# Key exponentials placed beside the context products, and the output weight split by ScalarE and VectorE

**Profiler page.** How to read it: one execution, slowest core, us unless ns; L and a number is a source line. 1 busy time by engine, 2 the same in 40 slices (tenths; PEclk the granted TensorE clock), 3 DMA queues, 4 the chain that set the end, 5 groups by cost and what they waited for, 6 DMA issues and landing times.

```text
span 1140.5 us, 16195 instructions
## 1 busy us (share of the span) xinstructions
PE 1083.6 (95%) x6032; PEld 886.2 (78%) x6032; DVE 704.3 (62%) x1530; ACT 363.2 (32%) x670; POOL 149.6 (13%) x145
## 2 busy tenths in 40 slices
PE   7999899999999999999899999999999999999995
PEld 6776898988777777776898887777777888787753
DVE  6567576479676567466666469675563215834586
ACT  2435466425311211136466515221310012011231
POOL 3430202000000000300202000000000803200027
PEclk9999899999999999999999999999999999999998
DMA  5400101003312112000101003211156201100001
GB/s 194 184 39 1 38 1 38 1 5 93 91 49 65 56 47 79 1 1 1 39 1 39 2 5 111 74 52 60 56 194 233 90 20 38 35 1 1 1 10 64
DMA packets 34653, 60.15 MB, mean 53 GB/s; under 512 B 19440, under 2 KB 20400, under 8 KB 33936
## 3 DMA queue, kind: packets, MB, share of 16 engines
q1 hardware_dynamic: 12688, 41.21, 11.1%
q10 hardware_dynamic: 21888, 17.87, 4.9%
HBM read 48.59 MB, written 10.49 MB: 52 GB/s over the span
## 4 chain that ended last, share of the span: by engine, by line
PE 78%; DVE 10%; ACT 5%; issue 4%; POOL 2%; DMA 1%; ACTq 0%; POOLq 0%; DVEq 0%
PE ps_a L529 10%; PE ps_a L531 10%; PE ps_a L530 10%; PE ps_v L529 9%; PE ps_v L530 8%; PE ps_v L531 8%; PE ps_v L747 5%; PE ps_a L911 5%; PE ps_a L550 3%; PE ps_a L673 2%; PE ps_v L758 2%; ACT work L1100 2%; DVE expk L1598 2%; ACT expk L1061 1%; PE ps_v L627 1%
## 5 line engine op out<-in xcount | busy, mean ns | idle before, releaser
L529 PE MATMUL ps_a<-ht_hi,w_hi 128*128 128x512 f32 x488 | 192.6, 395 | 2.6 <-DVE w_lo L1864 0.9
L531 PE MATMUL ps_a<-ht_hi,w_lo 128*128 128x512 f32 x488 | 190.1, 390 | 0.0
L530 PE MATMUL ps_a<-ht_lo,w_hi 128*128 128x512 f32 x488 | 190.0, 389 | 0.0
L1007 ACT ACTIVATE work<-ps_a,col_sb 128x512 f32<-128x512 f32 x96 | 66.4, 718 | 206.9 <-PE ps_a L531 142.8
L529 PEld LDWEIGHTS ps_a<-ht_hi,w_hi 128*128 128x128 f32 x488 | 91.6, 188 | 25.6 <-DVE headmask_r L1563 1.3
L1717 DVE TENSOR_TENSOR xm<-ps_v,xm 128x512 f32<-128x512 f32 x80 | 55.2, 690 | 85.9 <-PE ps_v L531 85.4
L531 PEld LDWEIGHTS ps_a<-ht_hi,w_lo 128*128 128x128 f32 x488 | 91.6, 188 | 19.6
L530 PEld LDWEIGHTS ps_a<-ht_lo,w_hi 128*128 128x128 f32 x488 | 91.7, 188 | 18.9
L529 PE MATMUL ps_v<-w_hi,f_hi 128*128 128x512 f32 x256 | 101.7, 397 | 0.0
L531 PE MATMUL ps_v<-w_hi,f_lo 128*128 128x512 f32 x256 | 99.7, 389 | 0.0
L530 PE MATMUL ps_v<-w_lo,f_hi 128*128 128x512 f32 x256 | 99.6, 389 | 0.0
(11 more groups left out here) (247 smaller groups left out, 2011.7 us busy)
## 6 DMA issues: line engine op xcount, KB each, us to landing
stage<-wstream SPq DMA_DIRECT2D x62, 512.0 KB, 3.7
adj_d<-adj_win ACTq DMA_DIRECT2D x16, 256.0 KB, 2.8
adj<-adj_d ACTq DMA_DIRECT2D x2, 2048.0 KB, 12.1
xt_d<-xt_hi SPq DMA_DIRECT2D x2, 1024.0 KB, 6.1
xt_d<-xt_lo SPq DMA_DIRECT2D x1, 2048.0 KB, 12.3
ht_hi<-xt_d ACTq DMA_DIRECT2D x1, 2048.0 KB, 7.8
ht_lo<-xt_d ACTq DMA_DIRECT2D x1, 2048.0 KB, 12.5
x_again<-x ACTq DMA_DIRECT2D x8, 256.0 KB, 9.1
```

What stands on the lines that cost most here:

```text
L529: nc.tensor.matmul(ps, left[0], right[0], start=first, stop=False)
L530: nc.tensor.matmul(ps, left[0], right[1], start=False, stop=False)
L531: return nc.tensor.matmul(ps, left[1], right[0], start=False, stop=last)
L1007: nc.scalar.activation(work[:, n % 4, :], psA[:, i % BANKS, :], func, **how).then_inc(a_empty, 1)
```

**Starting point.**

| what | value |
|---|---|
| median of three runs | 1140.31 us |
| profiled execution, its time / its span | 1142.38 / 1140.5 us |
| TensorE busy | 1083.6 us, 95% of the span |
| VectorE, ScalarE, GpSimd busy | 704.3, 363.2, 149.6 us |
| chain that ended last | TensorE 78%, VectorE 10%, ScalarE 5%, issue 4%, GpSimd 2% |
| attention with its context products, second layer | 549 to 650 us of the span |
| first tile of the output product, second layer | 654.99 to 657.84 us |
| deviations of tiles 0 to 3, second layer | 668.36 to 669.76 us on GpSimd |
| the same in the first layer | product from 229.09 us, deviations 242.43 to 243.84 us |
| weight piece of 128x1024, high part on ScalarE / low part on VectorE | 1.05 / 1.22 us |

**Computes.**

```python
def _softmax_kernel(x, proj, is_query):            # x: heads x rows x 64, proj: 256 x 64
    dd = einsum('bhnd,md->bhnm', x * dh ** -0.25, proj)
    diag = 0.5 * sum(x * x, -1) * dh ** -0.5
    stab = max(dd, -1) if is_query else max(dd, (-1, -2))
    return ratio * (exp(dd - diag[..., None] - stab) + 1e-4)
...
qp, kp = _softmax_kernel(q, proj[l], True), _softmax_kernel(k, proj[l], False)
ctx = einsum('bhnm,bhnd->bhmd', kp, v)
attn = einsum('bhnm,bhmd,bhn->bhnd', qp, ctx, d_inv)
x = x + (attn @ Wo[l] + bo[l])
h2 = _layernorm(x, ln2_s[l], ln2_b[l])
ff = gelu(h2 @ W1[l] + b1[l]) @ W2[l] + b2[l]
```

**Modification.** ScalarE takes 14 of a next pair's 16 key exponentials at the start of step 2, ahead of that step's query exponentials, and the other two at the end of step 3; before, it took 6, 5 and 5 at the ends of steps 2, 3 and 0. GpSimd no longer splits slot 3; ScalarE writes its high part at the end of step 14 of 16, VectorE its low part behind the maxima of step 15. GpSimd splits slot 4 when the first output tile's product is done, and no longer right after the last key maximum; its deviations still come behind that.

```diff
+BESIDE_CONTEXT = 14
...
                 for g in range(STEPS):
                     pair, s = divmod(g, NT // 2)
+                    if s == 2 and pair + 1 < NH // 2:
+                        exp_k(pair + 1, 0, BESIDE_CONTEXT)
                     for j in range(2):
...
                         take_turned(g - 1)
-                    for j in range(2):
-                        part_ = 2 * ((s + 2) % 4) + j
-                        if part_ < 6 and NT // 2 <= g + 2 <= STEPS + 1 and g + 2 < 4 * (NH // 2):
-                            exp_k((g + 2) // 4, (2 * NT * part_ + 5) // 6, (2 * NT * (part_ + 1) + 5) // 6)
+                    if s == 3 and pair + 1 < NH // 2:
+                        exp_k(pair + 1, BESIDE_CONTEXT, 2 * NT)
+                    if g == STEPS - 2:
+                        high_weight(L * MIX_SLOTS + 3, slot_number(3))
                 take_turned(STEPS - 1)
...
-                    if pair == 0:
-                        load(3, ("a", QK_ORDER[-1]))
...
+                pool.wait_ge(v_full, v0 + (MIX_V[("wo", 0)] + 1))
                 load(4, ("a", QK_ORDER[-1]))
                 both_halves(L * 4, LN_MIX)
...
+                def low_weight(s, slot):
+                    for j in range(PIECES):
+                        hi, lo = (w[:, slot, 2 * j:2 * j + 2, :].rearrange("p a b -> p (a b)") for w in (Whi, Wlo))
+                        dve.wait_ge(w_high, s * PIECES + (j + 1))
+                        nc.vector.tensor_tensor(lo, stage[:, j, :], hi.bitcast(f32), ALU.subtract).then_inc(w_split, 1)
...
                     if what == "ddq" and s == 2 and pair + 1 < NH // 2:
                         k_bias(pair + 1)
+                    if what == "ddq" and g == STEPS - 1:
+                        low_weight(L * MIX_SLOTS + 3, slot_number(3))
```

**Forecast.** In attention TensorE is close to full and waits for ScalarE's query exponentials. 10 us saved against 8.4 to 11.4 returned means no change that matters: 1139 us, 8 in 10 between 1131 and 1147.

**Effect.** The edit saved 0.56% of the run time.

The changed kernel takes 1133.94 us, the median of ten runs (1132.67 to 1138.26); the kernel before took 1139.43 us in ten runs (1137.12 to 1144.35). The ratio is 0.9944 with a 95% interval of 0.9926 to 0.9963: faster, by about half a per cent (5.5 us between the medians).

A forecast was written before the change was run, and what follows sets the result against it.

The forecast's parts named there:

- the other ends that it named: Whole kernel: 1152 us if exponentials start late, outlast each context product by 1 us and deviations wait longer; otherwise 1132 us.
- the issue time ahead of GpSimd's first low part: GpSimd's split of slot 4: 7.27 us of its 14.2 us is issue time behind a partition reduction, assumed to recur.
- the faster of these ends: Whole kernel: 1132 us if the issue time does not recur at the later split of slot 4.
- Fourteen exponentials fit beside a context product: ScalarE, attention: fourteen key exponentials take about 5.8 us and fit its about 10 us idle, if the key maximum arrives early.
- About 10 us saved by the exponentials: Attention, both layers: TensorE's waits for query exponentials, 5.1 us in the first and 5.0 in the second, should go.
- the first layer's longest wait, 2.5 us: First layer's attention start: wait put before any exponential that moves, so left out of the saving, leaving 5.1 us.
- The late split of slot 4 returns 3.2 us a layer, and up to 1.5 for the clock: After attention: later deviations start the transposes about 3.2 us later, 6.4 us over both layers; lower clock up to 1.5 each.
- The forecast's own ends for the deviations: GpSimd's deviations: ended at 669.76 us before, would end near 673.4 us behind the later split of slot 4.
- High and low parts on ScalarE and VectorE: End of attention: ScalarE's high parts, 2.1 us, charged 1 us a layer; VectorE's low parts hide behind attention products.

**Why the prediction was right, and which terms were off.**

The forecast was no change that matters, 1139 us with a range of 1131 to 1147; measured were 1133.9 us, about half a per cent faster. It held in kind: most of what the key exponentials save in attention is given back behind it by GpSimd's later split. Its figure was 5 us high, because a second saving was put at nothing. Neither of the other ends that it named came about: the fourteen exponentials did not outlast the context products, and the issue time ahead of GpSimd's first low part recurred (6.97 and 6.89 us). That the time came nearer to the faster of these ends, 1132 us, than to 1139 is chance, as its reason did not occur.

**The main cause.** The kernel is faster because the key exponentials left the path on which TensorE waited for query exponentials, and that works because GpSimd no longer splits a weight ahead of the next key maximum. With the exponentials put back in their old places and all else changed, the kernel took 1142.65 us, 8.7 more. With the output weight's split put back on GpSimd and all else changed, it took 1155.37 us, 21.4 more. The exponentials moved alone, with GpSimd as before, took 1142.74 us against 1140.05 for the kernel before. So moving the exponentials pays only with the split out of the way. The rest of the change does not pay alone either: with the exponentials in their old places, the split's removal took 4.6 us out of the stretches from first to last context product, and GpSimd's later split put 6.9 us between the last context product and the transposes of the normalised tiles (two layers, against the kernel before). What the removal does for the exponentials stands in GpSimd's key maximum for the second pair, in the kernel before:

```profile
556.66 0.37 POOL L1366 PARTITION_ALL_REDUCE kall<-kmax  x1 [7.09 <-issue]
```

It came 6.9 us after the first context product had begun (549.74 us). In the changed kernel it came at 542.47 us, as that product began (542.45).

**Fourteen exponentials fit beside a context product: held.** About 5.8 us were forecast, 5.70 measured, done 0.49 to 0.87 us before ScalarE's next input was ready. The forecast tied this to an early key maximum, and priced the exponentials outlasting a context product at 1 us each. A late maximum costs far more: with the split back on GpSimd it came at 565.6 us, as the last context product ended, and the first pair of each layer lost 10.4 and 9.1 us against the changed kernel.

**About 10 us saved by the exponentials: held; a second saving was put at nothing.** With the exponentials back in their old places, five waits of together 5.1 us a layer returned, first to last context product took 4.9 and 5.0 us longer than in the changed kernel, and the kernel took 8.7 us more. The term that failed is the first layer's longest wait, 2.5 us, which the forecast set aside as belonging to the start of attention; the second layer's, 2.7 us, was cut off by the window that was read, from 549 us. Counted from 536 us, the second layer of the kernel before shows it:

```profile
PE ps_a L646 <- ACT work L1100: 7.7, 6, 2.7
```

These two waits do lie ahead of the exponentials that move, but the other part of the change shortened them. TensorE's waits on this line fell from 7.6 and 7.7 us to 1.4 and 1.4, by 12.5. In the kernel before, the longest wait came from VectorE, whose bias instruction of 128x2 elements took 2.20 us while GpSimd wrote a low part, as VectorE's timeline of the kernel before shows:

```profile
543.14 0.19 DVE L1580 COPY ndiag<-ps_v 128x32 f32<-128x32 f32 x1
543.25 0.68 DVE L1692 TENSOR_REDUCE qmax<-ps_a 128x2 f32<-128x512 f32 x1
543.96 2.20 DVE L1695 SCALAR_TENSOR_TENSOR qbias<-qmax,ndiag 128x2 f32<-128x2 f32 x1
```

GpSimd's low part ran from 543.79 to 546.14 us there. In the changed kernel, with that split gone, the instruction takes 0.16 us:

```profile
538.66 0.16 DVE L1705 SCALAR_TENSOR_TENSOR qbias<-qmax,ndiag 128x2 f32<-128x2 f32 x1
```

The wait is 1.4 us, and the clock after it stays up: in 119.8 to 130 us of the span it was 0.75 before and 1.00 after. From first to last context product the profiled executions differ by 8.6 and 5.9 us, 14.5 in all: 9.9 us go with the place of the exponentials, and 4.6 with the split's removal.

The Trainium skill, "SBUF — State Buffer", section "Who interferes with whom", says: "A DVE instruction with two SBUF inputs contends with a GpSimd instruction that reads SBUF". The trace agrees: the bias instruction has two SBUF inputs and took 2.20 us, while the residual add, which has one input in PSUM, stayed at 0.69 us beside a low part of 2.39 us in the run that began the split of slot 4 earlier.

**The late split of slot 4 returns 3.2 us a layer, and up to 1.5 for the clock: held.** The wait of the transposes went from 0.61 us to 3.97 and 3.77, by 3.4 and 3.2, and the transposes themselves took 3.68 and 3.42 us in place of 1.97, in stretches where the granted clock was 0.54 and 0.64. The forecast's own ends for the deviations, 673.4 and 669.76 us, differ by 3.6 us and not by the 3.2 that it used. With that split begun as soon as VectorE had split the output weight, and nothing else altered, the kernel took 1124.4 us: the late start costs 8 us by the profiled executions and 9.5 by the medians, about as much as the exponentials bring.

**High and low parts on ScalarE and VectorE: nearly hidden, as forecast.** One us a layer was charged. In the second layer, the last context product to the first output product took 24.55 us after (617.82 to 642.37) and 23.97 before (631.02 to 654.99): 0.6 us. In the first layer it took 24.5 us after and 25.1 before.

So the profiled executions show 14.5 us saved from first to last context product and 6.5 us lost in the other stretches, 8.0 in all, where the medians differ by 5.5; the forecast had 10 saved and 8.4 to 11.4 returned. Two expectations of the runs fell short as well: 1135 to 1138 us for the exponentials alone (measured 1142.74), and 1142 to 1146 for the split back on GpSimd (measured 1155.37). Both had the loss in the first pair of each layer too small. From its first context product to the next pair's, the granted clock was 0.81 and 0.87 with the exponentials alone and 0.81 and 0.86 with the split back, where the changed kernel had 1.00, and TensorE waited 2.0 to 5.0 us there for the late exponentials.

What stays open: no run takes VectorE's held-up instruction away and leaves the late key maximum, or the other way round. The first layer of the run with the split back comes close to it: TensorE's wait ahead of the context products was 1.17 us, no longer than in the changed kernel, and the pair still lost 10.4 us behind the late exponentials. In the second layer that first wait was 2.77 us and the later one 5.04. So the late key maximum is the larger cost, but the shares of the 21.4 us were not measured apart.

**What to carry to other kernels.**

Work moved into an engine's idle time is hidden only if its inputs are there when the idle time starts: look for what produces them, and for what is queued ahead of that producer. A job put off to clear one stage lands in front of the next thing on the same engine's queue; here a split of 14 us, moved off attention, held up an instruction of 1.06 us that TensorE needed, and beginning the split earlier won 8 to 9.5 us. When a wait is set aside as out of reach, read first which instruction ran long just ahead of it, and beside what.

**What the runs showed of the hardware.**

- **GpSimd pays about 7 us each time it goes from a partition reduction to a two-input instruction, or back.** The first low part behind a reduction stood 6.7 to 7.7 us in issue time in every run, with its data there; the second did not. A reduction of the second pair behind a low part stood 6.9 to 7.3 us; reductions that follow each other started within 0.4 us of their input. It cost the kernel before a late key maximum, and it makes a split of 7 us one of 14. The queue of GpSimd shows a configuration instruction at the two lines between which it changes: eight of them at the line of the key maximum in the kernel before, four in the changed kernel, and as many at the line of the low part (one row of each kernel, by the key maximum's line; duration in ns, least, median, most):

```profile
L1366 POOLq MODIFY_POOL_CONFIG  x8: 11/11/11, 88.1 to 550.2; - x8
```
```profile
L1371 POOLq MODIFY_POOL_CONFIG  x4: 11/11/11, 90.1 to 513.0; - x4
```

  The Trainium skill, "GPSIMD Engine Reference", section "Instruction dispatch", tells of a load of approximately 6 us at the first call of a freshly loaded kernel of that engine, with no visible instruction. The 6.7 to 7.7 us seen here are somewhat longer, and they recur at each of these changes; that they are such a load, no run here shows.
- **A cast on VectorE slowed too.** The cast of the squares, 128x512, took 0.76 us beside GpSimd's cast of a weight piece at 536 us of the kernel before, and 0.43 us with GpSimd idle.
- **A wait of some us can cost more than itself.** With the output weight's split back on GpSimd, TensorE waited 5.04 us, and behind it it ran at a granted clock of 0.50, its lower level of 1.2 GHz, for the 10 us from 573 us on; sixteen attention products there took 3.31 us, against 1.73 at full clock in the changed kernel. Waits of 1.4 us in the changed kernel were followed by a granted clock of 1.00. After waits of 2.5 to 2.8 us it came out both ways: 0.50 for the 6 us from 547 us with the exponentials moved alone, and full speed with the output weight's split back on GpSimd. With the split of slot 4 begun earlier it fell to 0.56 (213 to 216.9 us) behind a wait of only 0.59 us, so the length of a wait alone does not tell.
